# Vision block in fp32 on one core: a new order on all engines, and the first layer norm's scaling moved from VectorE to ScalarE

## The chip, the core and the metric

The kernel runs on one core of one Trainium2 chip, as one launch. The engines of the core are TensorE (PE, matmuls and transposes), VectorE (DVE), ScalarE (ACT), GpSimd (POOL) and SyncE (SP, which issues most transfers). Each works through its own instruction list in order; semaphores hold it until another engine has got far enough. The metric is the device time of one execution in microseconds (us), of which the median of the runs is given.

## What is computed

The input is four images of 64 channels and 64 x 64 pixels. The reference, cut to its steps:

```python
y    = relu(bn(conv1(x)))                     # 64 -> 16 channels
wdyn = conv2(y)                               # nine weights for each pixel
h    = einsum('bckhw,bkhw->bchw', unfold3x3(x), wdyn).reshape(b, h * w, c)
h    = concatenate([cls, h], axis=1)          # 4097 tokens of 64
q, k, v = xpos(ln(h) @ WQ), xpos(ln(h) @ WK, downscale=True), ln(h) @ WV
h    = h + (q @ k.T * D) @ v                  # D[n, m] = 0.96875 ** (n - m), causal
top2 = one_hot(top_k(ln(h) @ Wg + bg, 2)).sum()
h    = h + sum over 8 experts of top2 * (gelu(ln(h) @ W1 + b1) @ W2 + b2)
```

Both layer norms are plain: subtract the mean, divide by the root of the variance plus 1e-5.

## The kernel before

Tokens are worked on in blocks. Block 0 is the class token; blocks 1 to 16 hold 512 tokens of each of two images, laid out as 128 partitions by eight groups (four chunks by two images) of 64 numbers. A block passes four stages: the nine tap products and their sum (`mul`, `add`), the first norm and attention in chunked form with a carried state, the second norm with gating, and the eight experts.

The stages are software-pipelined. `for f in range(1, LAST + 2)` is written out once for every engine; a turn f runs the experts of block f, the gate of block n = f + 1, the attention of block t = f + 2, the first norm of block m = f + 3 and the tap products of block f + 4. The lines ahead of that loop (the head) bring the pipeline up by hand. Nothing but the order in these lists and the semaphores decides when an instruction runs.

What matters on each engine in a turn:

- DVE: six products `mul` (two images for each of three image rows of taps; line L866, `prod`), `norm_mean`, `norm_sub`, `norm_sum` for both norms (L829, L834, L840; norm 0 is the first layer norm, norm 1 the second), `norm_scale` (L846), which multiplies the centred tokens by the reciprocal root into `ztok` (first norm) or `z2tok` (second), `spin` (cosines L895 and sines L899), `k_fold` and `q_fold` (L911, kr and qr), `f1_low` (L885), `gates` (L973 to L1003), `probs` (L923), `states` (L941), `carried` (L960), `attended` (L955, adds attention to the block) and `finish` (L1011).
- POOL: `rsqrt` (L270, a power of -0.5 of eight numbers a partition) for each norm, and eight `add` (L278), which sum the nine products of a block. Add a waits for the products of its image row: adds 1 and 2 for `mul` 0 and 1, adds 3 to 5 for `mul` 2 and 3, adds 6 to 8 for `mul` 4 and 5.
- PE: sixteen W1 steps (`w1_mm`, L628 and L629) and eight experts (`w2_mm`, L644, with the bias L641 first) of block f; transposes of `ztok` (`z_mm`), `z2tok` (`gt_mm`), kr and qr (`kt_mm`, `qt_mm`, L530) and of the gate's result (`f2_mm`, from `aux`), `score_mm`, `du_mm`, `pz_mm`, `at_mm` (L609).
- ACT: sixteen GELUs (L368), evictions of PSUM banks (`z_out`, `pz_out`, `f2_out` and others) and the squares of both norms (L316).

In the head block 1's taps are summed by PE and DVE, those of blocks 2 and 3 by PE (`tap_mm`, nine matmuls with the identity), and from block 4 on by POOL.

## Time and profile before

| | |
|---|---|
| Time, median of 3 runs | 532.93 us (532.16 to 534.01) |
| The profiled execution, its own time | 530.38 us |
| Its span, first to last instruction | 528.6 us |
| Granted TensorE clock, mean | 0.945 |

The profile is of one execution.
### The profile page before, as it was taken

What the parts mean: (1) busy time and instruction counts of PE and PEld (TensorE: products, weight loads), DVE (VectorE), ACT (ScalarE), POOL (GpSimd) and SP (SyncE); (2) the same over time, 40 slices, a digit from 0 to 9 for tenths busy, and PEclk for the clock granted to TensorE, in tenths of its full rate; (3) what the DMA queues carried; (4) which work ended last, traced back from release to release, by engine and by line L of the source; (5) the groups of instructions that cost most, each with busy time, mean ns of one, the idle gap of its engine ahead of it and who ended that gap; (6) DMA issues with size and microseconds to landing.
All of it is one profiled execution on the core that took longest, in us unless ns stands there. A gap on an engine that the chain in (4) does not pass through costs nothing.

```text
span 528.6 us, 8622 instructions
## 1 busy us (share of the span) xinstructions
PE 458.6 (87%) x3224; PEld 282.9 (54%) x3224; DVE 417.3 (79%) x748; ACT 270.8 (51%) x498; POOL 208.2 (39%) x151
## 2 busy tenths in 40 slices
PE   4589479647998989898989898989898989999996
PEld 0225255434665656565656565656565556666552
DVE  0378593699899999999999999999999998564510
ACT  2331224205565647474646464656565646665653
POOL 2010200376373737374645555556464744110100
PEclk9678769858899999999999999999999999999999
DMA  8796001010101110211111110202020001010101
GB/s 298 255 416 174 0 1 62 1 61 1 63 20 63 21 63 20 63 21 63 20 62 23 31 52 18 67 9 74 1 83 1 20 1 21 1 20 1 22 20 21
DMA packets 26325, 29.55 MB, mean 56 GB/s; under 512 B 22284, under 2 KB 22668, under 8 KB 25644
## 3 DMA queue, kind: packets, MB, share of 16 engines
q1 hardware_dynamic: 25852, 28.71, 17.5%
q8 instruction: 26, 0.43, 0.3%
q10 hardware_dynamic: 432, 0.30, 0.2%
q14 instruction: 15, 0.12, 0.1%
HBM read 24.22 MB, written 4.79 MB: 55 GB/s over the span
## 4 chain that ended last, share of the span: by engine, by line
DVE 46%; PE 29%; issue 13%; POOL 8%; DMA 2%; ACT 1%; DVEq 0%; SPq 0%; POOLq 0%; ACTq 0%
PE yb L644 7%; DVE prod L866 7%; POOL h L278 5%; PE zb L628 4%; DVE qr L911 4%; DVE gs L980 4%; DVE f_t L885 3%; PE zb L629 3%; POOL st L270 3%; DVE gs L986 3%; DVE kr L911 3%; DVE sinm L899 3%; DVE prob L923 2%; DVE z2tok L846 2%; DVE xm L834 2%
## 5 line engine op out<-in xcount | busy, mean ns | idle before, releaser
L278 POOL TENSOR_TENSOR h<-h,prod 128x512 f32<-128x512 f32 x91 | 132.5, 1456 | 109.5 <-DVE prod L866 103.2
L368 ACT ACTIVATE hid<-zb 128x512 f32<-128x512 f32 (+1 forms) x264 | 138.5, 586 | 36.8 <-PE yb L644 20.9
L644 PE MATMUL yb<-hid,w_t 128*64 128x512 f32 (+1 forms) x528 | 124.6, 596 | 0.0
L270 POOL TENSOR_TENSOR st<-st,neghalf 128x8 f32<-128x8 f32 (+1 forms) x34 | 53.6, 1577 | 170.0 <-DVE st L840 170.0
L628 PE MATMUL zb<-f_t,w_hi 128*128 128x512 f32 (+1 forms) x264 | 113.8, 431 | 1.3 <-issue 0.7
L629 PE MATMUL zb<-f_t,w_lo 128*128 128x512 f32 (+1 forms) x264 | 104.1, 395 | 0.0
L866 DVE TENSOR_TENSOR prod<-xt,wd 128x768 f32<-128x768 f32 x96 | 91.1, 985 | 0.8 <-DMA wd<-wdd 0.8
L628 PEld LDWEIGHTS zb<-f_t,w_hi 128*128 128x128 f32 x264 | 50.3, 190 | 27.8 <-ACT hid L368 16.1
L644 PEld LDWEIGHTS yb<-hid,w_t 128*64 128x64 f32 x528 | 34.0, 136 | 55.1 <-issue 44.4
L359 ACT ACTIVATE f_t<-mb 64x512 fp32r<-64x512 f32 (+1 forms) x33 | 19.2, 581 | 82.9 <-PE mb L489 78.8
L629 PEld LDWEIGHTS zb<-f_t,w_lo 128*128 128x128 f32 x264 | 50.5, 191 | 7.3 <-issue 0.2
L345 ACT ACTIVATE f_t<-mb 64x512 fp32r<-64x512 f32 (+1 forms) x33 | 19.2, 581 | 35.1 <-PE mb L489 32.1
L316 ACT ACTIVATE sq<-xm 128x512 f32<-128x512 f32 (+1 forms) x34 | 20.6, 610 | 27.8 <-DVE xm L834 27.5
L489 PE MATMUL mb<-ident,aux 128*128 128x128 f32 x64 | 10.9, 294 | 25.2 <-DVE aux L1003 25.2
L507 PE MATMUL mb<-body_t,z_t 64*128 64x128 f32 x258 | 22.0, 314 | 8.7 <-DVE h L955 7.1
L955 DVE TENSOR_TENSOR h<-h,mb 128x512 f32<-128x512 f32 x16 | 11.0, 687 | 22.2 <-PE mb L609 22.2
L1011 DVE TENSOR_TENSOR o_t<-h,mb 128x512 f32<-128x512 f32 (+1 forms) x17 | 11.1, 650 | 21.9 <-PE mb L657 21.9
L923 DVE TENSOR_TENSOR prob<-mb,body_t 128x1024 f32<-128x1024 f32 x16 | 19.4, 1215 | 10.5 <-PE mb L553 10.5
L840 DVE TENSOR_REDUCE st<-sq 128x8 f32<-128x520 f32 (+1 forms) x34 | 22.4, 660 | 5.8 <-ACT sq L316 5.7
L507 PEld LDWEIGHTS mb<-body_t,z_t 64*128 64x128 f32 x258 | 18.4, 213 | 15.0 <-issue 13.9
L885 DVE TENSOR_TENSOR f_t<-mb,f_t 64x512 fp32r<-64x512 f32 (+1 forms) x33 | 22.3, 676 | 2.8 <-ACT f_t L345 1.8
L834 DVE SCALAR_TENSOR_TENSOR xm<-st,h 128x512 f32<-128x512 f32 (+1 forms) x34 | 23.6, 695 | 1.1
(121 smaller groups left out, 693.3 us busy)
## 6 DMA issues: line engine op xcount, KB each, us to landing
xt<-xs SPq DMA_DIRECT2D x16, 792.0 KB, 4.3
out<-o_t SPq DMA_DIRECT2D x32, 128.0 KB
ximg<-x SPq DMA_DIRECT2D x2, 1024.0 KB, 7.0
ximg<-x SPq DMA_DIRECT2D x1, 2048.0 KB, 8.7
cos_t<-tabcos SPq DMA_DIRECT2D x1, 1792.0 KB, 13.9
sin_t<-tabsin SPq DMA_DIRECT2D x1, 1792.0 KB, 17.5
wd<-wdd SPq DMA_DIRECT2D x8, 144.0 KB, 3.2
wdd<-wsb SPq DMA_DIRECT2D x4, 144.0 KB
```

The costliest lines, as they stand in the source:

```text
L270: pool.tensor_tensor(st[i][:, 2, 0:w], st[i][:, 1, 0:w], neghalf[:, 0:w], ALU.pow).then_inc(rstd[i], 1)
L278: pool.tensor_tensor(acc, prod[:, 0] if a == 1 else acc, prod[:, a], ALU.add).then_inc(pool_sum, 1)
L368: act.activation(hid[:, s % 8, 0:w], zb[h % 3][:, 0:w], ACT.Gelu).then_inc(hid_sb, 1)
L507: last = pe.matmul(mb[:, b, cols], z_t[half, cols], qk_t[half, :], start=True, stop=True)
L628: pe.matmul(z[:, 0:w], w1_hi[:, we], f1_t[f % 2][:, cols], start=True, stop=False)
L629: pe.matmul(z[:, 0:w], w1_lo[:, we], f2_t[f % 2][:, cols], start=False, stop=True)\
L644: last = pe.matmul(y[D * b:D * b + D, 0:w], w2_t[:, e * D:e * D + D], hid[:, (nb * e + b) % 8, 0:w], start=False, stop=e == E - 1)
L834: dve.scalar_tensor_tensor(xm[i][:, 0:w, :], bc(st[i][:, 0, :], w), -1.0 / D, src[:, 0:w, :], ALU.mult, ALU.add).then_inc(centred[i], 1)
L866: dve.tensor_tensor(dst, win, w, ALU.mult).then_inc(tap_mul, 1)
L885: dve.tensor_tensor(f1_t[n % 2][other, cols], mb[half, 3, 0:w], f1_t[n % 2][half, cols].bitcast(F32), ALU.subtract).then_inc(f1_lo, 1)
L911: dve.tensor_tensor(dst[:, :, :, :], one, two, ALU.add).then_inc(done, 1)
L923: dve.tensor_tensor(prob[:, 0:nb, 0:n, :].rearrange("p b c k -> p (b c) k"), mb[:, 0:nb, 0:n * C].rearrange("p b (c k) -> p (b c) k", k=C) ...
```

## The change

- `scaled(j)` on ACT takes the place of `norm_scale(0, j, ...)` on DVE from block 4 on: eight activations of 128 x 64, each with its own column of `st[0]` as scale. DVE's `norm_sub` of the first norm waits, from block 5 on, until `scaled` of the block before has read the centred tokens.
- Every engine's turn is in another order. On DVE `attended` closes the turn of its block instead of opening the next one, `gates` is split in `logits` (two instructions, early) and the rest (later), `q_fold` comes before `k_fold`, and `norm_mean` of the first norm stands ahead of `spin`. On PE `z_mm` and `at_mm` close the turn; on POOL the last three adds of a block come at the end of the turn and add 1 ahead of the rsqrt.
- In the head block 3's taps are summed by POOL in place of PE, and block 2's attention is finished ahead of the loop.

The core of the diff:

```diff
             rsqrt(0, 2)
+            adds(3, 1, 9)
             rsqrt(0, 3)
-            adds(4, 1, 7)
+            adds(4, 1, 3)
+            rsqrt(1, 2)
+            adds(4, 3, 9)
             for f in range(1, LAST + 2):
-                if is_turn(f + 1):
+                adds(f + 4, 1, 2)
+                if is_turn(f + 1, 3):
                     rsqrt(1, f + 1)
-                adds(f + 3, 7, 9)
-                adds(f + 4, 1, 4)
+                adds(f + 4, 2, 6)
                 if is_turn(f + 3):
                     rsqrt(0, f + 3)
-                adds(f + 4, 4, 7)
+                adds(f + 4, 6, 9)
...
+            def scaled(j):
+
+                act.wait_ge(rstd[0], j + 1)
+                for k in range(8):
+                    ins = act.activation(ztok[j % 2][:, k, :], xm[0][:, k, :], ACT.Identity, scale=st[0][:, 2, k:k + 1])
+                ins.then_inc(normed[0], 1)
...
-            for s in range(8):
+            for s in range(6):
                 gelu(0, s)
-            y_out(0)
             f2_out(1)
-            for s in range(4):
-                gelu(1, s)
-            tap_out(3)
+            gelu(0, 6)
             kt_out(2)
             qt_out(2)
-            for s in range(4, 8):
+            gelu(0, 7)
+            y_out(0)
+            for s in range(6):
                 gelu(1, s)
+            pz_out(2)
+            gelu(1, 6)
+            gelu(1, 7)
+            square(1, 2)
...
-                if is_turn(n):
-                    pz_out(n)
-                if is_turn(f - 1, 1):
-                    gelu(f - 1, 15)
-                gelus(0, 2)
                 if is_turn(t):
                     z_out(t)
-                gelus(2, 4)
-                if is_turn(n):
+                gelus(0, 1)
+                if is_turn(n, 3):
                     square(1, n)
-                gelus(4, 5)
+                gelus(1, 3)
                 if is_turn(f - 1, 1):
                     y_out(f - 1)
-                gelus(5, 8)
+                gelus(3, 7)
+                if is_turn(t):
+                    qt_out(t)
                 if is_turn(n):
                     f1_high(n)
-                gelus(8, 11)
                 if is_turn(t):
                     kt_out(t)
-                    qt_out(t)
+                gelus(7, 8)
                 if is_turn(m):
                     square(0, m)
                 if is_turn(n):
                     f2_high(n)
-                gelus(11, 14)
+                gelus(8, 14)
+                if is_turn(m):
+                    scaled(m)
+                if is_turn(t):
+                    pz_out(t)
                 if is_turn(n):
                     f2_out(n)
-                gelus(14, 15)
+                gelus(14, 16)
...
-                w1(0, 2)
-                if is_turn(n):
-                    at_mm(n)
-                if is_turn(t):
-                    z_mm(t)
-                w1(2, 5)
+                w1(0, 3)
                 if is_turn(t):
                     qk_mm(t)
                 w2(f - 1, 6, 8)
-                w1(5, 8)
+                w1(3, 6)
                 if is_turn(f - 1):
                     yt_mm(f - 1)
-                w1(8, 11)
+                w1(6, 8)
                 if is_turn(n):
                     gt_mm(n)
+                if is_turn(t):
+                    qt_mm(t)
+                    kt_mm(t)
                 w2(f, 0, 3)
                 if is_turn(t):
-                    kt_mm(t)
-                    qt_mm(t)
+                    score_mm(t)
                 if is_turn(n):
                     gate_mm(n)
-                w1(11, 14)
-                if is_turn(t):
-                    score_mm(t)
-                w2(f, 3, 6)
+                w1(8, 11)
                 if is_turn(t):
                     pe.wait_ge(gate_read, n + 1)
                     du_mm(t)
+                w1(11, 14)
+                if is_turn(t):
+                    pz_mm(t)
+                w2(f, 3, 6)
                 if is_turn(n):
                     f2_mm(n)
-                w1(14, 15)
-                if is_turn(t):
-                    pz_mm(t)
-                w1(15, 16)
+                if is_turn(t):
+                    at_mm(t)
+                w1(14, 16)
+                if is_turn(m):
+                    z_mm(m)
...
+                if i == 0 and j > 4:
+
+                    dve.wait_ge(normed[0], j)
...
                 dve.wait_ge(u_done, t)
+                dve.wait_ge(pz_ps, t + 1)
...
             for i in range(2, 6):
                 mul(3, i)
-            for i in range(2):
-                mul(4, i)
             probs(2)
-            dve.wait_ge(tap_sb, 2)
+            states(2)
+            mul(4, 0)
+            mul(4, 1)
+            carried(2)
+            attended(2)
+            dve.wait_ge(h2_done, 3)
+            norm_centre(1, h2[2], 2)
+            dve.wait_ge(pool_sum, pool_adds(3))
             norm_centre(0, h1[0], 3)
-            states(2)
+            mul(4, 2)
             norm_sum(0, 3)
+            norm_sum(1, 2)
+            mul(4, 3)
             norm_scale(0, 3, ztok[1])
-            for i in range(2, 6):
-                mul(4, i)
+            mul(4, 4)
+            mul(4, 5)
             mul(5, 0)
...
 
-                if is_turn(n):
-                    attended(n)
+                if is_turn(n, 3):
                     dve.wait_ge(h2_done, n + 1)
                     norm_centre(1, h2[n % 3], n)
                 muls(f + 4, 1, 2)
-                if is_turn(n):
-                    carried(n)
+                if is_turn(m):
+                    dve.wait_ge(pool_sum, pool_adds(m))
+                    norm_mean(0, h1[m % 3], m)
+                if is_turn(n, 3):
                     norm_sum(1, n)
                 if is_turn(t):
                     spin(t)
                 if is_turn(n):
                     dve.wait_ge(gt_ps, n)
                     norm_scale(1, n, z2tok)
+                if is_turn(t):
+                    q_fold(t)
+                    k_fold(t)
+                muls(f + 4, 2, 4)
+                if is_turn(m):
+                    norm_sub(0, h1[m % 3], m)
                 if is_turn(f - 1):
                     finish(f - 1)
-                if is_turn(t):
-                    k_fold(t)
-                    q_fold(t)
-                if is_turn(m):
-                    dve.wait_ge(pool_sum, pool_adds(m))
-                    norm_mean(0, h1[m % 3], m)
                 if is_turn(n):
                     f1_low(n)
                 if is_turn(m):
-                    norm_sub(0, h1[m % 3], m)
-                muls(f + 4, 2, 4)
-                if is_turn(m):
                     norm_sum(0, m)
+                if is_turn(t):
+                    probs(t)
+                if is_turn(n):
+                    logits(n)
+                muls(f + 4, 4, 5)
+                if is_turn(t):
+                    states(t)
                 if is_turn(n):
                     gates(n)
-                if is_turn(t):
-                    probs(t)
-                    states(t)
-                muls(f + 4, 4, 5)
-                if is_turn(m):
-                    norm_scale(0, m, ztok[m % 2])
                 muls(f + 4, 5, 6)
                 muls(f + 5, 0, 1)
+                if is_turn(t):
+                    carried(t)
+                if is_turn(t):
+                    attended(t)
```

The order on DVE around the turn's boundary, before; `prod` are tap products, `u_in`, `u_car` the states, `st` and `xm` the statistics and the centred tokens, `h_0` to `h_2` the blocks:

```order
L923 TENSOR_TENSOR prob<-mb,body_t 128x1024
L941 SCALAR_TENSOR_TENSOR u_in<-u_car,mb 128x64
L941 SCALAR_TENSOR_TENSOR u_in<-u_in,mb 128x64 x2
L866 TENSOR_TENSOR prod<-xt,wd 128x12x64
L846 TENSOR_TENSOR ztok<-xm,st 128x512
L866 TENSOR_TENSOR prod<-xt,wd 128x12x64 x2
L955 TENSOR_TENSOR h_0<-h_0,mb 128x2x2x128
L829 TENSOR_REDUCE st<-h_0 128x8
L834 SCALAR_TENSOR_TENSOR xm<-st,h_0 128x512
L866 TENSOR_TENSOR prod<-xt,wd 128x12x64
L960 SCALAR_TENSOR_TENSOR u_car<-u_in,mb 128x64
```

The same stretch in the changed kernel (L1026 is the last instruction of `gates`, L980 is `carried`, L974 `attended`, L845 and L853 `norm_mean` and `norm_sub`, L859 `norm_sum`, L914 the cosines):

```order
L1026 COPY aux<-gs 128x4x16
L885 TENSOR_TENSOR prod<-xt,wd 128x12x64 x2
L980 SCALAR_TENSOR_TENSOR u_car<-u_in,mb 128x64
L974 TENSOR_TENSOR h_0<-h_0,mb 128x2x2x128
L845 TENSOR_REDUCE st<-h_0 128x8
L853 SCALAR_TENSOR_TENSOR xm<-st,h_0 128x512
L885 TENSOR_TENSOR prod<-xt,wd 128x12x64
L845 TENSOR_REDUCE st<-h_2 128x8
L859 TENSOR_REDUCE st<-sq 128x8
L914 TENSOR_TENSOR cosm<-mb,cos_t 128x1024
```

`gates` now stands directly ahead of the last two products, the scaling into `ztok` is gone, `carried` and `attended` close the turn, and a second `norm_mean` comes before the cosines.

DVE a little later in the turn, from the sines or `z2tok` on, before:

```order
L899 TENSOR_TENSOR sinm<-mb,sin_t 128x1024
L846 TENSOR_TENSOR z2tok<-xm,st 128x512
L1011 TENSOR_TENSOR o_t<-h_1,mb 128x512
L911 TENSOR_TENSOR kr<-cosm,sinm 128x512
L911 TENSOR_TENSOR qr<-cosm,sinm 128x512
L829 TENSOR_REDUCE st<-h_2 128x8
L885 TENSOR_TENSOR f_t<-mb,f_t 64x512 x2
L834 SCALAR_TENSOR_TENSOR xm<-st,h_2 128x512
L866 TENSOR_TENSOR prod<-xt,wd 128x12x64 x2
```

and in the changed kernel (L865 `norm_scale`, L930 the folds, L1034 `finish`, L904 `f1_low`, L942 `probs`, L987 the first of `logits`):

```order
L865 TENSOR_TENSOR z2tok<-xm,st 128x512
L930 TENSOR_TENSOR qr<-cosm,sinm 128x512
L930 TENSOR_TENSOR kr<-cosm,sinm 128x512
L885 TENSOR_TENSOR prod<-xt,wd 128x12x64 x2
L853 SCALAR_TENSOR_TENSOR xm<-st,h_2 128x512
L1034 TENSOR_TENSOR o_t<-h_1,mb 128x512
L904 TENSOR_TENSOR f_t<-mb,f_t 64x512 x2
L859 TENSOR_REDUCE st<-sq 128x8
L942 TENSOR_TENSOR prob<-mb,body_t 128x1024
L987 TENSOR_TENSOR gs<-mb,body_t 128x64
```

The folds follow `z2tok` without `finish` between them, with qr first, and the two products come before the first norm's `norm_sub`, ahead of `finish`.

PE around the transposes of kr and qr, before:

```order
L489 MATMUL mb<-ident,z2tok 128x128 x4
L641 MATMUL yb<-f_t,b_t 128x512
L644 MATMUL yb<-hid,w_t 64x512 x6
L530 MATMUL mb<-ident,kr 128x128 x4
L530 MATMUL mb<-ident,qr 128x128 x4
L524 MATMUL mb<-wg_t,f_t 128x16 x8
```

and in the changed kernel (L500 is the transpose, L541 `qt_mm` and `kt_mm`, L655 and L658 the experts, L567 `score_mm`, L535 `gate_mm`):

```order
L500 MATMUL mb<-ident,z2tok 128x128 x4
L541 MATMUL mb<-ident,qr 128x128 x4
L541 MATMUL mb<-ident,kr 128x128 x4
L655 MATMUL yb<-f_t,b_t 128x512
L658 MATMUL yb<-hid,w_t 64x512 x6
L567 MATMUL mb<-q_t,k_t 128x128 x8
L535 MATMUL mb<-wg_t,f_t 128x16 x8
```

The transposes of kr and qr have moved ahead of three experts and the bias.

## Rows read from the trace of the kernel before

**Rows 1.** The page, part 1: busy us of each engine (share), instructions.

```profile
PE 458.6 (87%) x3224; PEld 282.9 (54%) x3224; DVE 417.3 (79%) x748; ACT 270.8 (51%) x498; POOL 208.2 (39%) x151
```

**Rows 2.** Busy us by stretch: length, engines (instructions), PE clock, DMA share, GB/s.

```profile
249.70:276.80 27.10, 25.03 (x194) 16.01 (x194) 25.78 (x45) 15.95 (x30) 15.03 (x10) 1.00 0.15 40
...
438.33:463.02 24.69, 24.69 (x194) 16.04 (x195) 17.98 (x39) 15.87 (x29) 6.12 (x4) 1.00 0.06 12
```

**Rows 3.** Timeline of DVE: start, us, line, operation [idle before, releaser].

```profile
139.26 0.69 DVE L955 TENSOR_TENSOR h<-h,mb 128x512 f32<-128x512 f32 x1 [2.09 <-PE mb L609]
...
275.35 0.69 DVE L955 TENSOR_TENSOR h<-h,mb 128x512 f32<-128x512 f32 x1 [0.58 <-PE mb L609]
...
281.27 1.36 DVE L846 TENSOR_TENSOR z2tok<-xm,st 128x512 f32<-128x512 f32 x1
...
438.33 0.69 DVE L955 TENSOR_TENSOR h<-h,mb 128x512 f32<-128x512 f32 x1 [1.45 <-PE mb L609]
...
487.70 0.69 DVE L955 TENSOR_TENSOR h<-h,mb 128x512 f32<-128x512 f32 x1 [4.57 <-PE mb L609]
```

**Rows 4.** Timeline of DVE and POOL inside one turn, 256 to 276 us.

```profile
256.59 1.72 POOL L278 TENSOR_TENSOR h<-prod 128x512 f32<-128x512 f32 x1
...
257.10 1.76 DVE L911 TENSOR_TENSOR qr<-cosm,sinm 128x512 f32<-128x512 f32 x1
...
264.66 1.64 POOL L270 TENSOR_TENSOR st<-st,neghalf 128x8 f32<-128x8 f32 x1
...
264.75 0.22 DVE L980 TENSOR_TENSOR gs<-gs,gm 128x64 f32<-128x64 f32 x1
...
266.26 2.73 POOL L278 TENSOR_TENSOR h<-h,prod 128x512 f32<-128x512 f32 x2
...
266.30 1.31 DVE L980 TENSOR_TENSOR gs<-gs,gm 128x64 f32<-128x64 f32 x1
...
268.16 0.92 DVE L986 TENSOR_TENSOR gs<-gs,gm 128x64 f32<-128x64 f32 x1
...
273.99 1.92 POOL L278 TENSOR_TENSOR h<-h,prod 128x512 f32<-128x512 f32 x1 [5.00 <-DVE prod L866]
```

**Rows 5.** Lines L911 and L846: duration ns min/median/max, first and last start.

```profile
L911 DVE TENSOR_TENSOR kr<-cosm,sinm x16: 684/1182/1625, 44.5 to 470.7; 128x512 f32<-128x512 f32 x16
...
L911 DVE TENSOR_TENSOR qr<-cosm,sinm x16: 679/1758/1759, 45.1 to 471.3; 128x512 f32<-128x512 f32 x16
...
L846 DVE TENSOR_TENSOR ztok<-xm,st x17: 224/684/1739, 13.2 to 458.8; 128x512 f32<-128x512 f32 x16, 128x64 f32<-128x64 f32 x1
...
L846 DVE TENSOR_TENSOR z2tok<-xm,st x17: 217/1354/1358, 37.9 to 493.0; 128x512 f32<-128x512 f32 x16, 128x64 f32<-128x64 f32 x1
```

**Rows 6.** Timeline of PE in the turn after 463.02.

```profile
471.55 0.48 PE L641 MATMUL yb<-f_t,b_t 128*128 128x512 f32 x1
...
474.68 0.66 PE L530 MATMUL mb<-ident,kr 128*128 128x128 f32 x4
...
487.59 0.50 PE L628 MATMUL zb<-f_t,w_hi 128*128 128x512 f32 x1
```

**Rows 7.** ACT by line and form: busy us, mean ns, idle before.

```profile
L316 ACT ACTIVATE sq<-xm 128x64 f32<-128x64 f32 x2 | 0.5, 243 | 0.0
...
L380 ACT ACTIVATE y_c<-zb,bn_s 128x512 f32<-128x512 f32 x4 | 3.0, 770 | 5.9 <-PE zb L664 5.9
...
L368 ACT ACTIVATE hid<-zb 128x512 f32<-128x512 f32 x256 | 136.4, 596 | 29.3 <-PE yb L644 20.9 <-PE zb L629 5.2
```

**Rows 8.** Timeline of the head: POOL, DVE and PE, 105 to 115 us.

```profile
105.03 7.19 POOL L278 TENSOR_TENSOR h<-h,prod 128x512 f32<-128x512 f32 x4 [1.76 <-DVE prod L866]
...
111.03 1.73 DVE L834 SCALAR_TENSOR_TENSOR xm<-st,h 128x512 f32<-128x512 f32 x1
...
114.18 0.79 PE L628 MATMUL zb<-f_t,w_hi 128*128 128x512 f32 x1
...
114.29 1.21 DVE L895 TENSOR_TENSOR cosm<-mb,cos_t 128x1024 f32<-128x1024 f32 x1
```

More of the change, by code:

```diff
@@ L543, in qt_mm @@
                 pe.wait_ge(q_rot, t + 1)
+                if t > 0:
+                    pe.wait_ge(sin_mul, t)
+                else:
+                    pe.wait_ge(k_rot, 1)
                 rot_t(0, qr, t).then_inc(qt_ps, 1)
@@ L732, in _ @@
             qk_mm(2)
[L733 to L734 removed]
             pe.wait_ge(tap_sb, 1)
[L736 removed]
+            for s in range(6):
                 w1_mm(0, s)
@@ L739, in _ @@
                     w2_mm(0, s - 2)
-            w2_mm(0, 6)
-            w2_mm(0, 7)
             pe.wait_ge(f2_sb, 1)
             f2_mm(1)
-            for s in range(4):
-                w1_mm(1, s)
-            tap_mm(3, 3, 9)
+            w1_mm(0, 6)
+            w2_mm(0, 4)
             kt_mm(2)
             qt_mm(2)
-            for s in range(4, 8):
+            w1_mm(0, 7)
+            for e in range(5, 8):
+                w2_mm(0, e)
+            for s in range(3):
                 w1_mm(1, s)
             score_mm(2)
+            for s in range(3, 6):
+                w1_mm(1, s)
+            pe.wait_ge(gate_read, 2)
+            du_mm(2)
             w2_mm(1, 0)
+            pz_mm(2)
+            for s in range(6, 8):
+                w1_mm(1, s)
+            at_mm(2)
             w2_mm(1, 1)
-            pe.wait_ge(tap_sb, 2)
-            du_mm(2)
-            pz_mm(2)
+            z_mm(3)
             for f in range(1, LAST + 2):
-                n, t = f + 1, f + 2
+                n, t, m = f + 1, f + 2, f + 3
                 def w1(lo, hi):
@@ L971, in wide @@
                     return a.unsqueeze(2).broadcast_to([P, n, E])
-                step(dve.tensor_tensor(g, ps[:, :, 0:E], bg_t.unsqueeze(1).broadcast_to([P, n, E]), ALU.add))
-                settled()
-                dve.tensor_tensor(g, g, ps[:, :, E:2 * E], ALU.add).then_inc(gate_read, 1)
                 dve.wait_ge(gate_read, t + 1)
@@ L1077, in _ @@
             norm_scale(0, 2, ztok[0])
+            logits(0)
             gates(0)
             f1_low(1)
-            for i in range(2):
-                mul(3, i)
+            mul(3, 0)
+            mul(3, 1)
+            logits(1)
             gates(1)
```

48 lines of the change are left out of this document (23 added, 25 removed).

## Prediction

> **What bounds the kernel now.** I read the views in this order: busy shares, stretches of one turn, the instants of one DVE instruction, the timeline of one turn on DVE and POOL, then the tail and the head. PE has the largest share (87%), but share is not the bound: in a middle turn DVE works 25.78 of 27.10 us and PE 25.03, while in the turn after 438.33 the turn takes 24.69 us and PE is busy for all of it [rows 1, 2]. The reader is to see that PE alone could turn over in 24.69 us, and that up to turn 12 something else sets 27.19: the instruction that closes attention, `attended`, starts at 139.26 (block 3) and at 438.33 (block 14), 299.07 us for 11 turns [rows 3]. That something is DVE: its one wait for PE in a turn is 0.58 us [rows 3], the rest is work and gaps of some 0.03 us.
>
> Part of this "work" is waiting in disguise. `q_fold` and `k_fold` have the same shape and minima of 0.68 us, but medians of 1.76 and 1.18; `z2tok` takes 1.35 where the same operation into `ztok` takes 0.68 [rows 5]. Beside each long one POOL is adding taps: a comparison of the gate (L980) takes 0.22 us, and 1.31 when POOL's add began 0.04 us before it; L986 takes 0.92 and ends with the second add. It goes both ways: the add at 273.99 takes 1.92 us because a tap product is running; alone it takes some 1.27 [rows 4, 8]. So a DVE instruction with two SBUF inputs and a POOL add exclude each other. Lost on DVE per turn: 1.08 + 0.50 + 0.67 + 1.09 + 0.70 = 4.04 us.
>
> **The change, part by part.** (1) The scaling leaves DVE: 0.60 us of DVE time a turn (its 0.68 less the usual overlap of 0.08). (2) The order separates DVE's exclusive instructions from the adds. `gates` (15 instructions, the two long waits) now lies after adds 3 to 5 are through and before `mul 5` lets adds 6 to 8 start; the folds come before `mul 3`, which releases add 3. The waits at L980, L986 and the folds go, 3.37 us. `z2tok` keeps its 0.67: add 2 follows directly on the rsqrt that `z2tok` also waits for. New is a wait w at `norm_sub` of the second norm: `mul 5` ends some 2.4 us before `attended`; add 6 waits out `mul 0` (0.87) and ends 2.0 us after `mul 5`, adds 7 and 8 end at 3.4 and 4.85; `norm_sub` wants to start 1.44 us behind `attended`, at 3.85, and waits 1.0. L834 did so once already: 1.73 us, beside the last of the adds from 105.03 [rows 8]. Bounds of w: 0 and one add, 1.27. DVE's own turn is then 27.19 - 0.58 - 0.60 - 4.04 + 0.67 + 1.0 = 23.6 us, under PE's 24.69. DVE stops being the bound.
>
> (3) The loop between the engines. From the start of `attended` to `z2tok` lies 5.92 us now [rows 3]; without `carried` (0.13) and with the other norm's mean ahead of the cosines (0.61) it is 6.4. To the end of `k_fold` add 0.60 + 0.60 + 0.68, hand-overs of 0.1 and both waits, 1.0 + 0.75: 10.15 us until PE can begin `kt_mm`. From there PE runs to the end of `at_mm`. In the tail that is 474.68 to 487.6, 12.9 us; the new order puts three experts and the bias into it (471.55 to 474.68, 3.13), and takes one W1 step, one transposition and a change of kind out (0.9): 15.0 to 15.1 [rows 6]. The loop gives 25.2 us a turn, with both waits gone 23.4, and then PE's 24.69 holds. I take 25.15. Other crossings have slack by the same walk: `gated` 1.3 us before `f2_mm`, `qk_mm` 1.1 before `spin`, `norm_mean` of the first norm 1 us behind add 8; add 8 already lies in `norm_sub`'s wait.
>
> (4) ScalarE gets eight instructions of 128x64. The trace has none with a scale from a tile. Nearest rows: 0.243 us without pointers; two pointers make 0.770 of 0.596, so 0.087 each [rows 7]. 8 x 0.33 = 2.6 us without overlap. Lower bound 8 x 0.13 (one's columns alone) = 1.0, upper 8 x 0.60 = 4.8 (each as a 512-column one). ACT is busy 15.95 us of 27.10 [rows 2], so throughput hides it. Queued behind them are `pz_out`, `f2_out`, GELUs 14 and 15; PE waits for `pz_out` at `at_mm`. The scalings start about 18.3 us into PE's turn, `pz_out` then ends at 21.5, `at_mm` starts at 22.2: hidden with 0.7 to spare. At 4.8 us it would cost 1.5 a turn.
>
> The Trainium skill (ScalarE: Activation LUTs, "What ACT_TABLE_LOAD costs") gives 186 ns + 0.833 ns per column, 93 ns per pointer operand, and an overlap of 93 ns: as an estimate 8 x 0.24 = 1.9 us; rows and rule leave the sum alone.
>
> (5) Head. PE loses nine accumulating matmuls for block 3, POOL gets eight adds. I walked it by the same durations: `attended` 2 moves from 109.61 to some 92, since `pz_mm` and `at_mm` of block 2 no longer stand behind it in the loop, but POOL then owes two rsqrt, the scaled block's two adds and six more, each held up by the tap products (four adds took 7.19 us there [rows 8]). It is through at about 112.8, and the first norm's mean, which now stands AHEAD of `spin` 3, waits for it: `spin` 3 at 113.4 against 114.29 [rows 8]. Behind it PE has 15.0 us of work at full rate up to `at_mm` and three W1 steps, and its first W1 step here ran at half the clock (0.79 us against 0.50) [rows 6, 8]; I add 2.5 to 3.5 for that. `attended` 3 comes at 133.3 instead of 139.26. Bounds: 130.5 (no slow clock) and 138.
>
> (6) Tail. In the last turns there are no taps: 24.69 a turn. Behind `attended` 16 lie 40.9 us now [rows 3]; `at_mm` has moved ahead of four W1 steps (4 x 0.47 + 0.1), so 42.9.
>
> **Sum.** 133.3 + 11 x 25.15 + 2 x 24.69 + 42.9 = 502.3 us of span. The profiled run of before was 530.38 at a span of 528.6, so 504.1, and the median of the runs shown lies 2.55 above the profiled run: 506.6.
>
> **A rule against it.** In the trace the rsqrt (L270, 1.64 us, also on POOL) does not hold DVE up: L980 began 0.09 us behind one and took 0.22 [rows 4]. So in the new order the rsqrt beside `mul 4` costs nothing. If it did hold, `mul 4` would start up to 1.64 us later, with `states` and `gates` behind it: `gated` loses its 1.3 us of slack and 0.3 a turn shows, 510 us. The Trainium skill (SBUF — State Buffer, "Reading the diagram") says that any GpSimd op takes the shared pair "for the whole instruction"; for the adds the trace agrees, for the rsqrt it does not.
>
> **Rivals.**
> - A: the loop's two waits vanish or fall elsewhere, PE bounds at 24.69. For it: w hangs on a window of 1 us. 11 x 0.46 = 5 us less: 501.5. Chance 0.13.
> - B: one more wait of up to one add (1.27 us) enters the loop or DVE stays the bound because the exclusions only move, as if the scaling alone had gone (27.19 - 0.60 = 26.6). For it: add 1 stands ahead of the rsqrt that `z2tok` needs. Against: 1.5 us of reserve on DVE's own turn before that part matters. 26.4 to 26.6: 520 to 522. With smaller parts of it (the rsqrt above) chance 0.21 for 510 to 523.
> - C, slower: the eight scalings. The break-even is 25.15 + (cost - 3.3) = 27.19, a cost of 5.3 us or 0.67 each, beyond the row of a 512-column instruction. At 0.8 each the turn is 28.3, 541 us. The same sign would come if one of them waited for the one before to drain. Chance 0.06.
> - D: the change does not do what it says, since the gain of the turns is lost in the head (the mean that waits for POOL ahead of `spin`). It would need 24 us there, against a walk that shows a gain; chance 0.03 for within 0.3%.
> My forecast, 503 to 510, has 0.57.
>
> **How the numbers follow.** The likeliest case gives 506.6. Range 499 to 522: it takes in A, B, and a head between its bounds; out are C, D and the edges, under 0.2. 0.3% (1.6 us) is about what can be told from no change. Faster 0.91, same 0.03, slower 0.06.
>
> **What would show it.** `attended` every 25.15 us (24.7 to 25.3) in the middle; L980, L986 and the folds at 0.22 and 0.68; the second norm's `norm_sub` near 1.7 us; `z2tok` near 1.35; PE without idle but some 0.4 us at the transposition of kr; ACT's eight in 1.8 to 2.6 us; `spin` 3 near 113. I am wrong if DVE stays busy through the turn, if ACT shows in front of `at_mm`, or if the first turns come later than before.

## Result, and the profile after

| | before | after |
|---|---|---|
| Time, median of four runs | 532.62 us (532.16 to 534.01) | 507.26 us (506.96 to 507.75) |
| Profiled execution, its own time | 530.38 | 507.75 |
| Its span | 528.6 | 505.8 |
| Granted TensorE clock, mean | 0.945 | 0.944 |

The ratio is 0.9521, with a 95% interval of 0.95 to 0.9541: faster. Predicted were 506.6 us and 499 to 522. The 532.93 us of the first table is the median of three of the four runs before; the fourth took 532.32.

The page of the changed kernel, parts 1 and 4 (the second line is the chain that ended last, as shares of the span):

```profile
PE 454.0 (90%) x3206; PEld 280.6 (55%) x3206; DVE 376.2 (74%) x735; ACT 292.2 (58%) x601; POOL 211.8 (42%) x159
...
PE 86%; DVE 5%; POOL 3%; DMA 2%; issue 1%; ACT 1%; SPq 0%; DVEq 0%; POOLq 0%; ACTq 0%
```

Against [rows 1], DVE has lost 41 us and ACT gained 21. The same two stretches as in [rows 2], a middle turn and a last one, with the columns given there:

```profile
236.84:262.00 25.16, 25.16 (x194) 16.05 (x195) 22.64 (x43) 17.69 (x38) 14.43 (x11) 1.00 0.15 42
437.99:462.91 24.92, 24.92 (x194) 16.10 (x195) 14.29 (x34) 15.14 (x29) 1.64 (x1) 1.00 0.05 12
```

DVE's timeline, to be laid beside [rows 3 to 5]: `attended` is L974, `norm_sub` L853, `norm_scale` L865, the gate's comparison L1003, the folds L930.

```profile
135.97 0.69 DVE L974 TENSOR_TENSOR h<-h,mb 128x512 f32<-128x512 f32 x1 [1.34 <-PE mb L623]
...
245.86 0.68 DVE L930 TENSOR_TENSOR kr<-cosm,sinm 128x512 f32<-128x512 f32 x1
...
255.34 0.23 DVE L1003 TENSOR_TENSOR gs<-gs,gm 128x64 f32<-128x64 f32 x1
...
262.00 0.69 DVE L974 TENSOR_TENSOR h<-h,mb 128x512 f32<-128x512 f32 x1 [1.53 <-PE mb L623]
...
263.45 1.43 DVE L853 SCALAR_TENSOR_TENSOR xm<-st,h 128x512 f32<-128x512 f32 x1
...
269.13 1.38 DVE L865 TENSOR_TENSOR z2tok<-xm,st 128x512 f32<-128x512 f32 x1
...
462.91 0.69 DVE L974 TENSOR_TENSOR h<-h,mb 128x512 f32<-128x512 f32 x1 [3.27 <-PE mb L623]
```

`attended` of block 14 starts at 413.07, so a turn is (413.07 - 135.97) / 11 = 25.19 us, where it was 27.19. The gate's comparison and the fold are short again; `norm_sub` (1.43 for 0.69) and `z2tok` (1.38 for 0.69) are the two waits that are left. POOL beside them, then ACT's scalings and `pz_out` (L338), then PE's transpositions of qr and kr, and the end of the loop in a middle and in a last turn (`f2_mm` writes from `aux`, L623 is `at_mm`):

```profile
259.56 4.77 POOL L278 TENSOR_TENSOR h<-h,prod 128x512 f32<-128x512 f32 x3 [5.09 <-DVE prod L885]
...
268.65 1.30 POOL L278 TENSOR_TENSOR h<-h,prod 128x512 f32<-128x512 f32 x1
```

```profile
256.69 2.02 ACT L325 ACTIVATE ztok<-xm,st 128x64 f32<-128x64 f32 x8
258.62 0.58 ACT L338 ACTIVATE at_sb<-mb 128x512 f32<-128x512 f32 x1
```

```profile
245.99 0.66 PE L541 MATMUL mb<-ident,qr 128*128 128x128 f32 x4
246.59 0.66 PE L541 MATMUL mb<-ident,kr 128*128 128x128 f32 x4
...
260.85 1.11 PE L623 MATMUL mb<-body_t,at_sb 64*128 64x64 f32 x16
...
436.25 0.66 PE L500 MATMUL mb<-ident,aux 128*128 128x128 f32 x4
436.83 1.11 PE L623 MATMUL mb<-body_t,at_sb 64*128 64x64 f32 x16
```

The eight scalings take 2.02 us, `pz_out` ends at 259.20, and `at_mm` starts at 260.85 without an idle time in front of it. The wait of the loop is at kr: the fold that makes it ends at 246.54 and its transposition starts at 246.59, 0.60 us behind that of qr, where it is 0.43 in a last turn (447.11 to 447.54). The views of PE list no idle time there.

The head, to be laid beside [rows 8], POOL and then DVE (L845 is `norm_mean` of block 4, L914 the cosines of block 3):

```profile
99.42 1.64 POOL L270 TENSOR_TENSOR st<-st,neghalf 128x8 f32<-128x8 f32 x1 [8.44 <-DVE st L859]
...
103.92 2.35 POOL L270 TENSOR_TENSOR st<-st,neghalf 128x8 f32<-128x8 f32 x1
106.24 8.94 POOL L278 TENSOR_TENSOR h<-h,prod 128x512 f32<-128x512 f32 x6
```

```profile
115.22 0.69 DVE L845 TENSOR_REDUCE st<-h 128x8 f32<-128x512 f32 x1 [6.76 <-POOL h L278]
115.82 1.22 DVE L914 TENSOR_TENSOR cosm<-mb,cos_t 128x1024 f32<-128x1024 f32 x1
```

**Where the time came from.** The span fell by 22.8 us: 11 turns by 2.00 each give 22.0, the head 3.3 (`attended` 3 at 135.97, was 139.26), the two last turns take back 0.5 (24.92 for 24.69) and the tail 2.0 (42.89 for 40.9). The medians lie 25.4 apart, 2.5 more, because the profiled execution of the kernel before (530.38) was faster than all four runs behind its median.

A row that the prediction did not use is the first line of PE's waits in the kernel before (us in total, times, longest):

```profile
PE mb L489 <- DVE aux L1003: 25.2, 12, 2.4
```

`f2_mm` waited 2.1 us for the gate's result in each turn. PE has no such line after the change. From `attended` at 248.19 to `f2_mm` at 269.86 lay 21.67 us of DVE's work, from there to the next `attended` 5.49 us of PE's: 27.16, the turn. So the bound was a loop through `gates` and back through PE, not DVE's work as a whole. The second experiment tests that. The same instants in the changed kernel: `gates` ends at 258.61 and `f2_mm` starts at 260.26, so that loop now has 1.65 us of slack.

### The profile page after: what moved, and what is told of

Same layout as the page of the kernel before. It is cut to its first block, busy times and chain, and to the rows that moved or that the text cites. A ratio compares the mean times of both kernels' runs of the same rounds, so it can differ in the third digit from the quotient of the medians.

```text
span 505.8 us, 8722 instructions
## 1 busy us (share of the span) xinstructions
PE 454.0 (90%) x3206; PEld 280.6 (55%) x3206; DVE 376.2 (74%) x735; ACT 292.2 (58%) x601; POOL 211.8 (42%) x159
## 4 chain that ended last, share of the span: by engine, by line
PE 86%; DVE 5%; POOL 3%; DMA 2%; issue 1%; ACT 1%; SPq 0%; DVEq 0%; POOLq 0%; ACTq 0%
PE yb L658 24%; PE zb L642 14%; PE zb L643 12%; PE mb L500 5%; PE mb L541 4%; PE mb L567 4%; PE mb L518 3%; PE mb L535 3%; PE mb L623 3%; PE mb L598 3%; POOL h L278 2%; PE mb L582 2%; PE mb L607 2%; PE mb L671 1%; PE mb L691 1%
## 5 line engine op out<-in xcount | busy, mean ns | idle before, releaser
L278 POOL TENSOR_TENSOR h<-h,prod 128x512 f32<-128x512 f32 x98 | 139.2, 1420 | 121.8 <-DVE prod L885 113.0
L378 ACT ACTIVATE hid<-zb 128x512 f32<-128x512 f32 (+1 forms) x264 | 140.5, 589 | 59.6 <-PE zb L643 58.4
L658 PE MATMUL yb<-hid,w_t 128*64 128x512 f32 (+1 forms) x528 | 126.4, 600 | 0.0
L658 PEld LDWEIGHTS yb<-hid,w_t 128*64 128x64 f32 x528 | 34.7, 138 | 55.4 <-issue 48.8
L369 ACT ACTIVATE f_t<-mb 64x512 fp32r<-64x512 f32 (+1 forms) x33 | 19.2, 581 | 33.8 <-PE mb L500 29.6
L974 DVE TENSOR_TENSOR h<-h,mb 128x512 f32<-128x512 f32 x16 | 11.0, 688 | 32.1 <-PE mb L623 32.1
L853 DVE SCALAR_TENSOR_TENSOR xm<-st,h 128x512 f32<-128x512 f32 (+1 forms) x34 | 30.9, 909 | 0.7
L845 DVE TENSOR_REDUCE st<-h 128x8 f32<-128x512 f32 (+1 forms) x34 | 22.2, 654 | 9.4 <-POOL h L278 6.8
L1034 DVE TENSOR_TENSOR o_t<-h,mb 128x512 f32<-128x512 f32 (+1 forms) x17 | 11.1, 653 | 23.2 <-PE mb L671 23.2
L278 POOL TENSOR_TENSOR h<-prod 128x512 f32<-128x512 f32 x14 | 17.8, 1273 | 23.5 <-DVE prod L885 23.5
L859 DVE TENSOR_REDUCE st<-sq 128x8 f32<-128x520 f32 (+1 forms) x34 | 22.3, 661 | 5.7 <-ACT sq L319 5.3
L904 DVE TENSOR_TENSOR f_t<-mb,f_t 64x512 fp32r<-64x512 f32 (+1 forms) x33 | 22.3, 676 | 5.7 <-ACT f_t L355 4.7
L325 ACT ACTIVATE ztok<-xm,st 128x64 f32<-128x64 f32 x104 | 26.3, 334 | 0.3
L500 PE MATMUL mb<-ident,z2tok 128*128 128x128 f32 x64 | 10.7, 293 | 17.4 <-DVE z2tok L865 17.4
L343 ACT ACTIVATE q_t<-mb 128x512 f32<-128x512 f32 (+1 forms) x17 | 9.8, 579 | 27.3 <-PE mb L541 27.3
```

The costliest lines, as they stand in the source:

```text
L278: pool.tensor_tensor(acc, prod[:, 0] if a == 1 else acc, prod[:, a], ALU.add).then_inc(pool_sum, 1)
L325: ins = act.activation(ztok[j % 2][:, k, :], xm[0][:, k, :], ACT.Identity, scale=st[0][:, 2, k:k + 1])
L378: act.activation(hid[:, s % 8, 0:w], zb[h % 3][:, 0:w], ACT.Gelu).then_inc(hid_sb, 1)
L500: last = pe.transpose(mb[:, i, c * C:c * C + C], tok[:, 2 * c:2 * c + 2, :].rearrange("p b d -> p (b d)"), ident[:, :])
L658: last = pe.matmul(y[D * b:D * b + D, 0:w], w2_t[:, e * D:e * D + D], hid[:, (nb * e + b) % 8, 0:w], start=False, stop=e == E - 1)
L853: dve.scalar_tensor_tensor(xm[i][:, 0:w, :], bc(st[i][:, 0, :], w), -1.0 / D, src[:, 0:w, :], ALU.mult, ALU.add).then_inc(centred[i], 1)
```

## The experiments

The turn is the distance of `attended` from block 3 to block 14, over 11. Up to `attended` 2 all kernels built on the changed one but "adds early" and "taps 3 on PE" run the same work, and it starts at 94.06 to 96.20 us: the head varies by that much from one execution to the next, so small differences of `attended` 3 say nothing by themselves.

| kernel | built on | median us | ratio to before (95%) | `attended` 3 | turn |
|---|---|---|---|---|---|
| scaling on VectorE | after | 511.44 | 0.9611 (0.9596 to 0.9625) | 135.95 | 25.53 |
| scaling on ScalarE | before | 533.2 | 1.0006 (0.9991 to 1.0021) | 139.94 | 27.32 |
| add 2 late | after | 504.54 | 0.9478 (0.9464 to 0.9493) | 136.05 | 24.92 |
| mean 4 late | after | 507.78 | 0.9538 (0.9526 to 0.9551) | 137.53 | 25.15 |
| scalings twice | after | 508.67 | 0.9542 (0.9509 to 0.9575) | 135.73 | 25.24 |
| small adds | before | 494.47 | 0.9272 (0.9243 to 0.9301) | 131.32 | 24.69 |
| small adds, block 4 | after | 500.06 | 0.9381 (0.9352 to 0.9411) | 127.53 | 25.19 |
| y transposed later | add 2 late | 505.35 | 0.9484 (0.9458 to 0.951) | 136.03 | 24.95 |
| adds early | add 2 late | 502.54 | 0.9443 (0.9416 to 0.9471) | 133.04 | 24.92 |
| taps 3 on PE | add 2 late | 512.47 | 0.9628 (0.9594 to 0.9662) | 144.18 | 24.92 |
| f2 between experts | add 2 late | 506.34 | 0.951 (0.9483 to 0.9536) | 134.99 | 25.07 |

**1. The scaling back on DVE, in the new order** (`scaled` and DVE's wait for it are gone).

```diff
                 if is_turn(n):
                     gates(n)
+                if is_turn(m):
+                    norm_scale(0, m, ztok[m % 2])
                 muls(f + 4, 5, 6)
```

> The changed kernel with the first norm's scaling back on VectorE, between the gates and product 5; the order stays new. My account: the gates end as now, product 5 and with it adds 6 to 8 come 0.60 us later, while the attention of the block comes when TensorE gives it; the second norm's subtraction then waits 0.60 us longer for add 8, and it lies on the loop that is already 0.25 us over TensorE's own turn. So 25.8 us a turn against 25.2, 11 turns, about 514 us. Rival (VectorE waits 1.53 us per turn ahead of the attention, so 0.6 us more work is hidden): 507.3 us, within 0.3% of the changed kernel. Rival (the move of the scaling is what brought the gain): towards 520 us or more.

511.44 us. The turn grew by 0.34, less than I had expected. POOL and DVE around the boundary:

```profile
261.80 5.12 POOL L278 TENSOR_TENSOR h<-h,prod 128x512 f32<-128x512 f32 x3 [5.70 <-DVE prod L880]
```

```profile
263.65 0.69 DVE L969 TENSOR_TENSOR h<-h,mb 128x512 f32<-128x512 f32 x1 [0.93 <-PE mb L621]
...
265.70 2.04 DVE L880 TENSOR_TENSOR prod<-xt,wd 128x768 f32<-128x768 f32 x1
```

The 0.60 us push `mul 5` and with it POOL's last three adds back. `norm_sub` now gets in between two of them, and the product behind it waits instead: 2.04 us for 0.95. So the moved scaling is worth 0.34 us a turn in the new order, 4.2 us of the medians.

**2. The scaling on ACT, in the old order** (`norm_scale` of the first norm is gone from DVE's turn, and `norm_sub` waits for `scaled` as in the change).

```diff
                 if is_turn(m):
+                    scaled(m)
                 if is_turn(n):
                     f2_out(n)
```

> The kernel before with only the scaling of blocks 4 and up moved to ScalarE, put where ScalarE idles 5.7 us ahead of the second eviction of the gate; all orders old. My account: in the old order the block's attention already waits 0.58 us for TensorE's last attention matmuls, which follow the gates by a fixed 5.5 us of TensorE work, so 0.60 us less on VectorE behind the gates turns into 0.60 us more waiting; the turn stays near 27.2 us, 531 to 533 us. Rival (VectorE bounds the turn, less work is less time): 26.6 us a turn, about 526 us. Second rival (ScalarE delays the GELUs behind it): above 534 us.

533.2 us, no difference. Ten of the eleven turns take as long as before, 27.16 us but for the first (27.44). The eleventh took 28.66 in the profiled execution: from 433.4 to 437.0 us, behind PE's wait of 2.07 us for `gates`, the granted clock was 0.55 and then 0.51, its lower level, where it was 1.00 in the turn shown below with the same wait. That turn makes the 27.32 of the table. PE and DVE in one turn:

```profile
270.51 0.66 PE L497 MATMUL mb<-ident,aux 128*128 128x128 f32 x4 [2.07 <-DVE aux L1013]
```

```profile
276.02 0.69 DVE L965 TENSOR_TENSOR h<-h,mb 128x512 f32<-128x512 f32 x1 [1.19 <-PE mb L617]
```

DVE does 0.60 us less in a turn, and its wait ahead of `attended` grows from 0.58 [rows 3] to 1.19. PE waits for `gates` as before. The scaling stood behind `gates`, outside the loop.

**3. Add 2 held back until `z2tok` is through.**

```diff
+                if is_turn(f + 4):
+                    pool.wait_ge(tap_mul, 6 * (f + 3) + 4)
                 adds(f + 4, 2, 6)
```

> The changed kernel, but GpSimd's add 2 waits until product 3 is done, so that it no longer runs while VectorE wants to scale the second norm. My account: that scaling takes 0.68 us instead of 1.37, the loop through the transposes of q and k falls 0.4 us under TensorE's own turn, and the turn is 24.92 us as in the last turns: 11 x 0.25 = 2.7 us less, about 504.5 us. Rival (the last turns are faster because they have no tap products, not because of this loop): no change, 507.3 us. Rival (adds 3 to 5 come 1.3 us later and hold up the rsqrt and ScalarE's scaling): slower than 507.3 us.

504.54 us. The middle turn and `z2tok` in it:

```profile
235.73:260.65 24.92, 24.92 (x194) 16.10 (x195) 23.14 (x43) 17.56 (x38) 15.65 (x10) 1.00 0.16 45
```

```profile
237.17 0.69 DVE L855 SCALAR_TENSOR_TENSOR xm<-st,h 128x512 f32<-128x512 f32 x1
237.78 2.04 DVE L887 TENSOR_TENSOR prod<-xt,wd 128x768 f32<-128x768 f32 x1
...
243.20 0.68 DVE L867 TENSOR_TENSOR z2tok<-xm,st 128x512 f32<-128x512 f32 x1
```

The wait at `z2tok` was in the loop: with it gone the turn is that of the last turns, in which nothing but PE sets the time. The other wait of the loop has not gone but moved: `attended` now comes earlier against POOL's last adds, `norm_sub` (L855) slips in between them with its 0.69, and the product behind it waits, 2.04 us for 0.94. DVE's way to kr is shorter by 0.69 + 0.74 - 1.10 = 0.33 us, and of that the turn takes 0.27, since PE then holds: the transposition of kr starts 0.19 us after kr is done (245.09 to 245.28), where it was 0.05.

**4. The scalings made twice** (ScalarE also waits for its own scalings of the block before).

```diff
-                for k in range(8):
-                    ins = act.activation(ztok[j % 2][:, k, :], ...)
+                for dst in (spare, ztok[j % 2]):
+                    for k in range(8):
+                        ins = act.activation(dst[:, k, :], ...)
```

> The changed kernel in which ScalarE makes each of the eight scalings twice, the first time into a spare tile that nothing reads: 16 instructions, 4.0 us instead of 2.02. My account: pz_out now ends 1.6 us before at_mm needs it, so 0.4 us of the extra 2.0 show in each turn: turn 25.6, some 511.5 us. Rival: ScalarE has throughput to spare and all of it is hidden, 507.3 us. Rival: the scalings lie in the loop as they are and every microsecond of them counts: turn 27.2, 529 us or more.

508.67 us, a turn of 25.24 where I had expected 25.6. ACT, PE and DVE:

```profile
256.39 2.02 ACT L329 ACTIVATE spare<-xm,st 128x64 f32<-128x64 f32 x8
258.31 2.00 ACT L329 ACTIVATE ztok<-xm,st 128x64 f32<-128x64 f32 x8
```

```profile
260.85 1.11 PE L627 MATMUL mb<-body_t,at_sb 64*128 64x64 f32 x16 [0.24 <-ACT at_sb L342]
```

```profile
263.45 1.12 DVE L857 SCALAR_TENSOR_TENSOR xm<-st,h 128x512 f32<-128x512 f32 x1
```

ACT has become a wait of `at_mm`, but a small one. POOL's adds start from `mul 5`, which does not wait for `attended`; when `attended` comes later against them, `norm_sub` waits 0.31 less (1.12 for 1.43), so the loop gets back what it loses. Rival C of the prediction charged every microsecond of the scalings above 3.3 to the turn. Here they take 4.0, which would be 0.7 a turn, and it is 0.05.

**5. Small adds in the kernel before.** Seven of a block's eight adds cover 8 columns, so the taps are not summed.

```diff
-                pool.tensor_tensor(acc, prod[:, 0] if a == 1 else acc, prod[:, a], ALU.add)
+                few = h1[q % 3][:, 0:1, 0:8]
+                pool.tensor_tensor(few, few, prod[:, a, 0:1, 0:8], ALU.add)   # a > 1
```

> The kernel before in which seven of the eight POOL adds of a block cover 8 columns in place of 512, so the nine taps are not summed from block 4 on. Its data flow and all waits are the same, only the time for which POOL holds its operands is short. My account: VectorE's long instructions (the gate comparison 1.31, the second 0.92, the folds, z2tok 1.35) fall back to their short times, 4.04 us a turn, its own turn falls under PE's 24.69, and the turn becomes 24.7: some 503 to 507 us. Rival: these instructions are long for another reason (operands, hand-overs), the turn stays 27.2 and the time 530 to 533. Rival: the loop between the engines, which the order before also has, holds at some 25.5: 513 us.

494.47 us, the turn exactly PE's own. A middle turn, and from the next one the comparison that took 1.31 us in [rows 4]:

```profile
230.07:254.76 24.69, 24.69 (x194) 16.04 (x195) 22.01 (x45) 15.88 (x29) 7.35 (x10) 1.00 0.16 44
```

```profile
271.79 0.23 DVE L984 TENSOR_TENSOR gs<-gs,gm 128x64 f32<-128x64 f32 x1
```

DVE's busy time falls from 25.78 [rows 2] to 22.01, by 3.8 of the 4.04 us that the prediction counted. All of those waits lie ahead of the end of `gates`, in the loop. That DVE waited for the sums themselves is no rival: in a middle turn before, its one idle time was the 0.58 us for PE [rows 3]. What I had left out is the head: `attended` 3 comes 7.9 us earlier too, and 11 x 2.50 + 7.9 = 35.4 of the 35.5 us by which the span fell.

**6. The head: the mean of block 4 behind the cosines.** For the first turn alone `norm_mean` stands behind product 3.

```diff
                 muls(f + 4, 2, 4)
+                if m == 4:
+                    dve.wait_ge(pool_sum, pool_adds(m))
+                    norm_mean(0, h1[m % 3], m)
```

> The changed kernel, but in the first turn alone the first norm's mean of block 4, which waits for GpSimd's last add, stands behind product 3 instead of ahead of the cosines. My account: the cosines start near 108.6 us instead of 115.8, but scaling, folds and products 2 and 3 each wait for one of the adds still running, so the fold of k ends some 4 to 5 us earlier and the attention of block 3 comes 3 to 5 us earlier: 502 to 504.5 us. Rival (the head is bound by GpSimd's adds whatever VectorE does in between): within 1 us of 507.3. Rival (the whole wait of 6.8 us comes back): about 500.5 us.

507.78 us, no gain; my account fell. POOL and DVE:

```profile
108.03 9.77 POOL L278 TENSOR_TENSOR h<-h,prod 128x512 f32<-128x512 f32 x6
```

```profile
110.17 1.21 DVE L914 TENSOR_TENSOR cosm<-mb,cos_t 128x1024 f32<-128x1024 f32 x1
...
113.25 1.75 DVE L930 TENSOR_TENSOR qr<-cosm,sinm 128x512 f32<-128x512 f32 x1
...
116.59 3.96 DVE L885 TENSOR_TENSOR prod<-xt,wd 128x768 f32<-128x768 f32 x2
```

The cosines come 5.65 us earlier, but then the folds and the two products wait for the same adds one by one, and `f1_low` starts at 122.39 where it did at 122.47. From `attended` 2 to 3 it takes 41.33 us, and 41.56 in the changed kernel.

**7. The head: small adds for block 4 alone** (its taps are not summed; the edit is that of 5 with `q == 4` as its condition, in the changed kernel).

> The changed kernel in which, for block 4 alone, seven of the eight POOL adds cover 8 columns in place of 512, so that block's taps are not summed. My account of the head: POOL's adds of block 4 (six of them 8.94 us, from 106.24 to 115.2) are what the first norm's mean of block 4 waits for, ahead of the cosines of block 3; with them gone POOL is through when the last product is, and also the products run at 0.87 in place of up to 2. Cosines then come at some 109 to 110 in place of 115.8, and attended 3 at 130 to 132 in place of 135.97: 502 to 504 us. Rival, for which the run with the mean behind product 3 speaks: something on PE (the low clock, the experts' work there) holds the head, and the time stays 507.3 with attended 3 at 135 to 136.

500.06 us:

```profile
108.21 1.21 DVE L918 TENSOR_TENSOR cosm<-mb,cos_t 128x1024 f32<-128x1024 f32 x1
...
127.53 0.69 DVE L978 TENSOR_TENSOR h<-h,mb 128x512 f32<-128x512 f32 x1 [1.34 <-PE mb L627]
```

The cosines come 7.6 us earlier, `attended` 3 8.4 and the turns are as they were. POOL's adds of block 4 bound the head.

**8. The head: two of these adds ahead of the rsqrt**, where POOL is idle for 8.44 us in the changed kernel and 7.34 in that of 3.

```diff
-            rsqrt(0, 3)
             adds(4, 1, 3)
+            rsqrt(0, 3)
             rsqrt(1, 2)
```

> The kernel of e3 in which POOL's first two adds of block 4 in the head stand ahead of the first norm's rsqrt of block 3, not behind it. My account: the cosines of block 3 wait for POOL's last add of block 4, and POOL's chain runs without a break from its rsqrt at 100.14 to 115.9; ahead of that it is idle for 7.34 us while the two products it needs are done at 93.6. Two adds (1.26 + 1.53 us) leave the chain: the last add ends at some 113, the cosines come at 113.7 in place of 116.55, attended 3 at 133.2 in place of 136.05, and the time is 501.7 us against e3's 504.5. Rival: the adds run beside VectorE's attended and second norm and push them back, or the low clock on PE takes the gain; 504.5.

502.54 us, `attended` 3 at 133.04 as expected (38.29 us after `attended` 2, and 40.92 in the kernel of 3), and the fastest kernel here in which all the work is done. POOL and DVE:

```profile
93.33 1.27 POOL L278 TENSOR_TENSOR h<-prod 128x512 f32<-128x512 f32 x1 [0.90 <-DVE prod L887]
```

```profile
113.10 0.69 DVE L847 TENSOR_REDUCE st<-h 128x8 f32<-128x512 f32 x1 [5.37 <-POOL h L278]
```

**9. The head: block 3's taps back on PE.**

```diff
-            adds(3, 1, 9)                # POOL
+            tap_mm(3, 0, 3)              # PE, behind score_mm(2)
+            tap_mm(3, 3, 9)              # PE, behind three W1 steps
+            tap_out(3)                   # ACT, ahead of pz_out(2)
```

With it go the counts of the waits, and on PE one expert stands ahead of `du_mm(2)` and no longer behind it.

> The kernel of e3 in which block 3's taps are again summed by PE in the head (nine matmuls into a bank, one copy by ScalarE) and not by POOL. This undoes one part of the change. My account: POOL was idle for 7.34 us behind block 3's adds in any case and its chain for block 4 starts with the rsqrt at 100, so taking block 3's adds away gives nothing, and nine matmuls (about 3 us there) and a copy stand ahead of the second block's states on PE: attended 2 and all behind it 1 to 3 us later, 505 to 508 us. Rival: POOL's work as a whole bounds the head, and with eight adds less attended 3 comes at 131 to 133: 500 to 502 us.

512.47 us, slower than both accounts said. PE (L702 are the tap matmuls; two rows of it for each) and DVE:

```profile
88.64 2.84 PE L702 MATMUL mb<-prod,ident 128*128 128x512 f32 x6
...
92.71 5.31 PE L702 MATMUL mb<-prod,ident 128*128 128x512 f32 x12
```

```profile
99.78 0.22 DVE L966 SCALAR_TENSOR_TENSOR u_in<-u_car,mb 128x64 f32<-128x64 f32 x1 [9.80 <-PE mb L585]
```

Up to the next instruction the nine matmuls take 2.28 and 4.75 us, 0.78 each at a granted clock of 1.00, and I had put them at less than half of that, 3 us in all. DVE's states of block 2 wait 9.80 us for PE (0.98 in the kernel of 3), 1.6 of them for the bias and that expert. `attended` 2 comes at 103.44 in place of 95.13. So handing block 3's taps to POOL was a gain of 8 us against this form of it; where the nine matmuls would cost least was not tried.

**10. and 11. PE's order.** Two edits of the kernel of 3, by which PE's own turn of 24.92 was to be shortened. First the experts' output transposed two W1 steps later:

```diff
-                w1(3, 6)
+                w1(3, 8)
                 if is_turn(f - 1):
                     yt_mm(f - 1)
-                w1(6, 8)
                 if is_turn(n):
                     gt_mm(n)
```

> The kernel of e3 (add 2 waits for product 3), with the transposition of the experts' output moved two W1 steps later on PE, directly ahead of the transposition of z2tok. My account: with e3 PE is the bound, busy for all of a turn of 24.92 us, and in its timeline each change of kind costs some 0.1 us (the W1 step behind another kind takes 0.48 or 0.50 where one behind a W1 step takes 0.39). One change fewer makes the turn 24.82; 14 turns give 1.3 us: 503.2 us against e3's 504.5. Rival: the order of the kinds does not matter, the turn stays 24.92, 504.5. Rival: the transposed output comes too late for VectorE's finish, and the turn is longer than 24.92.

505.35 us, a turn of 24.95; my account fell:

```profile
244.13 0.60 PE L673 MATMUL mb<-ident,y_sb 128*128 128x128 f32 x4
244.56 0.60 PE L502 MATMUL mb<-ident,z2tok 128*128 128x128 f32 x4
```

Four transpositions ahead of another four take 0.43 from start to start; ahead of a W1 step 0.36, and the step behind them 0.09 more. That alone would save 0.02; but the last two W1 steps ahead of the transpositions take 0.50 and 0.48 where 0.47 is usual, and the turn is 0.03 longer. Then `f2_mm` between two experts:

```diff
-                w2(f, 3, 6)
+                w2(f, 3, 5)
                 if is_turn(n):
                     f2_mm(n)
+                w2(f, 5, 6)
```

> The kernel of e3 in which PE transposes the gate's result (f2_mm) one expert earlier, so that an expert and not that transposition stands directly ahead of at_mm. In e3 PE is busy for all of its 24.92 us; in the order before its last turns took 24.69, and by its timeline 0.16 of the 0.23 lies at f2_mm, which takes 0.59 up to the start of at_mm where it took 0.42 up to a W1 step. My account: between two experts it takes some 0.44 and at_mm starts no later for it, so a turn is 24.77 to 24.85 and the time 502.5 to 504. Rival: the place does not matter, or the gate's result is not ready a whole expert earlier: 24.92 or more, 504.5 or more.

506.34 us, a turn of 25.07; this fell too:

```profile
257.60 0.66 PE L502 MATMUL mb<-ident,aux 128*128 128x128 f32 x4
258.19 1.08 PE L660 MATMUL yb<-hid,w_t 128*64 128x512 f32 x4
```

`f2_mm` takes 0.59 up to an expert just as it does up to `at_mm`, and 0.42 up to a W1 step in the last turns before (457.59 to 458.01). What follows the transposition matters, not its place. The expert ahead of `at_mm` takes 1.01 up to it (258.19 to 259.20), where three experts in a row take 0.91 each up to `f2_mm` in the kernel of 3: one more crossing.

## Why the prediction held, point by point

- **(1), the scaling leaves DVE, 0.60 us a turn.** Right as busy time, wrong as a term of the turn. In the old order it was worth nothing (experiment 2), in the new one 0.34 (experiment 1). The step that failed is in the first part: "That something is DVE". I had read DVE's waits and not PE's. It also takes from rival B its price of 26.6 for "the scaling alone": that turn is 27.16.
- **(2), the exclusion.** Right: experiment 5 shows in the old order that these long instructions are what held the turn above PE's own. In the new order L1003, L1009 and the folds are short, the 3.37 us forecast. Which of the moves on DVE and PE brings how much of the 2.00 us a turn was not tested one by one; only the scaling was (0.34). w is 0.74 (1.43 - 0.69), predicted 1.0. DVE's own turn was put at 23.6 and is 25.17 - 1.53 = 23.64.
- **(3), the loop.** 25.15 predicted, 25.19 measured, but two errors of 0.4 cancel. From `attended` to the transposition of kr lie 9.75 us, not 10.15: w is 0.26 shorter and the rest lies in overlaps. From there to the next `attended` it is 15.41, not 15.0 to 15.1. 0.17 of that is `f2_mm` ahead of `at_mm`, 0.06 `du_mm` between W1 steps (0.62, was 0.56); the same 0.23 makes the last turns 24.92, where I had taken 24.69 over from the old order. Experiment 3 brings about what rival A supposes, one wait gone and the other fallen elsewhere: PE holds at 24.92, and the gain is 3 us and not 5.
- **(4), ScalarE.** Eight in 2.02 us, within the bounds; the lower one's 0.13 apiece comes out of none of the [rows 7], and nothing hangs on it. Each lasts some 0.33, as I had it; the difference to my 2.6 is that they overlap, which I left out. The Trainium skill (ScalarE: Activation LUTs, "What ACT_TABLE_LOAD costs") has the overlap in its figures: the estimate from them was 1.9 us, and the trace agrees within some 0.1. The slack ahead of `at_mm` is 1.65 us in place of 0.7. Doubling the cost showed that the slack is real, and that what exceeds it is mostly given back at `norm_sub`.
- **(5), the head.** `attended` 3 came 2.7 us later than forecast (135.97, 133.3), the largest error of the sum. The mechanism was right, its size was off. POOL was through at 115.2, not 112.8: `attended` 2 came at 94.41 and not near 92, and the second rsqrt took 2.35 us and not 1.64. Experiments 7 and 8 show that this chain bounds the head, and 6 that the adds hold DVE's later instructions as well as the mean. From the cosines to `attended` 3 I had 19.9 us; it took 20.15.
- **(6), the tail.** 42.9 predicted, 42.89 measured.
- **The sum.** 502.3 of span, measured 505.8: the head 2.7, the turns 0.4, the last turns 0.5. That the median is off by only 0.7 us is luck: I had put the median 2.55 above the profiled run, and it lies 0.49 below it, which takes back 3.0 of the 3.5.
- **"A rule against it".** Half right. An rsqrt already under way held no DVE instruction up, and `mul 4` beside it cost the turn nothing (last section). The other way there is a hold: behind a product the rsqrt took 2.35. The Trainium skill (SBUF — State Buffer, "Reading the diagram") has any GpSimd op hold the shared pair for the whole instruction; for the rsqrt the product's row, 0.95 us, does not bear that out.
